# Banded attention: the second batch's node transposed beside the first one's, its norm and a mask copy placed behind unit step 48

**Profiler page.** The page is one execution under the profiler, slowest core; times in us unless marked ns, Lnnn a source line. Parts: engine busy times, 40 slices in busy tenths (PEclk is TensorE's granted clock), DMA queues, the critical chain, the costliest instruction groups (busy, mean ns, idle before and its releaser), DMA issues.

```text
span 3172.3 us, 71028 instructions
## 1 busy us (share of the span) xinstructions
PE 2903.2 (92%) x20799; PEld 1430.3 (45%) x20799; DVE 2417.1 (76%) x4401; ACT 2090.6 (66%) x4155; POOL 1538.9 (49%) x1714
## 2 busy tenths in 40 slices
PE   6759999999999999999666599999999999999993
PEld 4533444444444444443455334444444444444432
DVE  4558888888888888886476688888888888888852
ACT  2316777777777777776566367777777777777771
POOL 2134555555555555552576545555555555555515
PEclk9969999999999999999766699999999999999996
DMA  3134555555555555552011345555555555555522
GB/s 104 47 102 110 125 124 124 124 124 124 124 124 124 124 124 124 123 123 70 16 39 34 105 109 126 124 124 123 123 123 123 124 124 124 124 124 122 123 72 71
DMA packets 257430, 344.99 MB, mean 109 GB/s; under 512 B 63642, under 2 KB 208558, under 8 KB 238894
## 3 DMA queue, kind: packets, MB, share of 16 engines
q1 hardware_dynamic: 257326, 343.62, 45.0%
HBM read 220.25 MB, written 87.30 MB: 97 GB/s over the span
## 4 chain that ended last, share of the span: by engine, by line
PE 82%; POOL 5%; issue 4%; DVE 4%; ACT 2%; DMA 1%; SPq 1%; POOLq 0%; ACTq 0%; DVEq 0%
PE bank L1052 22%; PE bank L1071 22%; PE bank L1078 21%; PE bank L994 3%; PE bank L1014 3%; PE bank L1003 3%; PE bank L1028 3%; PE bank L1025 2%; DVE negm L1491 1%; POOL rstd L675 1%; ACT pt L1292 1%; POOL nodes L807 1%; PE bank L978 0%; SPq L456 0%; DVE arena L1528 0%
## 5 line engine op out<-in xcount | busy, mean ns | idle before, releaser
L1491 DVE TENSOR_REDUCE negm<-bank 128x1 f32<-128x512 f32 x3072 | 1906.7, 683 | 439.4 <-PE bank L1071 438.1
L1292 ACT ACTIVATE pt<-bank 128x512 f32<-128x512 f32 x3072 | 1667.7, 594 | 635.4 <-PE bank L1078 594.9
L1071 PE MATMUL bank<-arena 96*128 96x512 bf16 x3072 | 1180.6, 385 | 31.3 <-DVE negm L1491 26.6
L1078 PE MATMUL bank<-arena 99*128 99x512 bf16 x3072 | 1170.5, 382 | 11.0 <-ACT pt L1292 7.2
L1052 PE MATMUL bank<-pt,va 128*32 128x512 f32 x6144 | 768.2, 604 | 0.0
L745 POOL TENSOR_TENSOR qparts<-qh,unit 128x512 bf16<-128x512 f32 x96 | 99.9, 1041 | 985.9 <-ACT qh L1301 985.9
L1078 PEld LDWEIGHTS bank<-arena 99*128 99x128 bf16 x3072 | 297.7, 97 | 499.3 <-ACT pt L1292 378.4
L1071 PEld LDWEIGHTS bank<-arena 96*128 96x128 bf16 x3072 | 300.0, 98 | 471.1 <-issue 309.6
L1052 PEld LDWEIGHTS bank<-pt,va 128*32 128x32 f32 x6144 | 158.1, 109 | 291.7 <-issue 290.0
L758 POOL TENSOR_TENSOR o_low<-o_low,rcp_rows 128x512 f32<-128x512 f32 x96 | 122.8, 1279 | 97.7 <-DMA rcp_rows<-reciprocals_between 97.7
L994 PE MATMUL bank<-nodes,wqk 128*128 (+2 forms) x576 | 140.7, 329 | 16.3 <-DMA wqk<-projections 16.3
(11 more groups left out here) (169 smaller groups left out, 2799.9 us busy)
## 6 DMA issues: line engine op xcount, KB each, us to landing
arena<-parts_between SPq DMA_DIRECT2D x192, 384.0 KB, 5.6
arena<-parts_between SPq DMA_DIRECT2D x192, 256.0 KB, 5.9
parts_between<-qparts SPq DMA_DIRECT2D x96, 384.0 KB, 8.1
parts_between<-kparts SPq DMA_DIRECT2D x96, 384.0 KB, 2.5
xv<-nodes SPq DMA_DIRECT2D x102, 256.0 KB, 2.4
arena<-parts_between SPq DMA_DIRECT2D x192, 128.0 KB, 6.7
rcp_rows<-reciprocals_between SPq DMA_DIRECT2D x768, 32.0 KB, 1.8
wqk<-projections SPq DMA_DIRECT2D x96, 129.0 KB, 2.1
```

The source lines that it names most:

```text
L1071: mm(s_ring[((r * H + h) * C + c) % S_BANKS][:, :], stack_q[r][0:ROWS, h, c * P:(c + 1) * P], stack_k[r][0:ROWS, h, :], start=True, stop=T ...
L1078: mm(t_ring[c % T_BANKS][:, :], stack_k[tr_][0:ROWS + PARTS, th, c * P:(c + 1) * P], stack_q[tr_][0:ROWS + PARTS, th, :], start=True, stop ...
L1292: nc.scalar.activation(pt[:, keep(c, tr_, th), :], t_ring[c % T_BANKS][:, :], ACT.Exp, scale=float(DH) ** -0.5).then_inc(exp_done, 1)
L1491: nc.vector.tensor_reduce(out=negm[:, r, c, h:h + 1], in_=s_ring[((r * H + h) * C + c) % S_BANKS][:, :], op=ALU.max, axis=AX.X, negate=Tru ...
```

**Timings so far.**

| what | value |
|---|---|
| median of 3 runs | 3180.15 us (3174.51 to 3180.65) |
| the profiled execution's own time | 3174.11 us |
| its span | 3172.3 us |
| TensorE matmul busy | 2903.2 us, 92% |
| VectorE busy | 2417.1 us, 76% |
| ScalarE busy | 2090.6 us, 66% |
| GpSimd busy | 1538.9 us, 49% |
| mean granted TensorE clock | 0.945 |
| 1520 to 1540 us: PE, DVE, ACT, POOL busy of 20 us; granted clock | 14.75, 5.44, 5.92, 5.09; 0.82 |
| 1540 to 1560 us: the same | 8.01, 14.80, 7.55, 14.78; 0.50 |

**Reference program.**

```python
x = x + _L0_attn_a_ref(_layernorm(x), k, v, ...)
x = x + _L0_ffn_ref(_layernorm(x), ...)           # six nodes, its output normed with ln_g, ln_b
x = x + _L0_attn_b_ref(_layernorm(x), Wq, Wk, Wv, Wo, slopes)
x = x + _L0_ffn_ref(_layernorm(x), ...)

def _L0_attn_b_ref(x, Wq, Wk, Wv, Wo, slopes):    # banded attention
    q, k, v = projections of x, 16 heads of 8
    scores = einsum('bqhd,bkhd->bhqk', q, k) / sqrt(dk) + slopes * rel
    scores = where(abs(pos[:, None] - pos[None, :]) <= 16, scores, -inf)
    return einsum('bhqk,bkhd->bqhd', softmax(scores), v) @ Wo.T

def _L0_ffn_ref(inputs, ...):
    for c in range(6):
        nodes[c] = act_w[c] * mha(q, k, v) + q
    return _layernorm(nodes[5], ln_g, ln_b)
```

**Modification.** The transposes of the second batch's node (`node_to_tokens(1)`) stand right behind those of the first one's, after step 47, and go to bank 2 (of the first scores) instead of bank 4; the query projection of the first batch goes to bank 1 instead of bank 2. Its measuring and norm on VectorE stand after step 48, where they stood after step 49 behind the first maxima, and GpSimd's root for it moves likewise. Of the two mask copies one (`vbd[0]`) stands behind them, after a wait for the transposed scores of unit 46, and one (`vbd[1]`) stays.

```diff
--- before.py
+++ after.py
@@ -206,9 +206,9 @@
 
         bank = [ctx.enter_context(nc.psum_tensor(f"bank{i}", [P, S], F32)) for i in range(8)]
         o_bank, misc = bank[5:7], bank[7]
-        y_banks = [bank[0], bank[4]] + [misc] * (B - 2)
+        y_banks = [bank[0], bank[2]] + [misc] * (B - 2)
         xt_banks = [bank[1], bank[6]] + [misc] * (B - 2)
-        q_banks = [bank[2], bank[5]] + [bank[6]] * (B - 2)
+        q_banks = [bank[1], bank[5]] + [bank[6]] * (B - 2)
         k_banks = [bank[0], bank[6]] + [misc] * (B - 2)
         v_banks = [bank[6], bank[5]] + [bank[6]] * (B - 2)
         v_rests = [bank[5], bank[6]] + [misc] * (B - 2)
@@ -824,6 +824,7 @@
                 input_normalised(0)
 
             def second():
+                root("y", 1, 1e-6, 1)
                 pool.wait_ge(b_masks, 3)
                 spread_queries(0, 0)
                 spread_queries(0, 1)
@@ -831,8 +832,6 @@
             def head(b):
                 if live_b(b):
                     spread_values(b)
-                if b == 0:
-                    root("y", 1, 1e-6, 1)
                 if live_b(b + 1):
                     gain(b + 1)
                     input_normalised(b + 1)
@@ -1154,7 +1153,7 @@
                 last.then_inc(b_y, 1)
 
             def node_to_tokens(b):
-                at_least(pe, bv_out, b)
+                at_least(pe, bv_out, b if b > 1 else 0)
                 pe.wait_ge(node_ins[b % 3], landed(b, b % 3, 0))
                 to_width(tokens(ndb[b % 3][:, :]), y_banks[b]).then_inc(y_full, 1)
 
@@ -1166,6 +1165,7 @@
             def first():
                 pe.wait_ge(s_free, C * H * UNITS)
                 node_to_tokens(0)
+                node_to_tokens(1)
 
             def second():
                 turn_inputs(0)
@@ -1180,7 +1180,6 @@
                     pe.wait_ge(o_low_out, UNITS)
                     pe.wait_ge(o_high_out, UNITS)
                     project_values(0)
-                    node_to_tokens(1)
                 if live_b(b):
                     windowed_scores(b, 1)
                 if live_b(b - 1):
@@ -1615,11 +1614,7 @@
                 if live_b(b):
                     maxima(b, 0)
                 if b == 0:
-                    for v_ in vbd:
-                        nc.vector.tensor_copy(v_[:, :, QUAD * DB:VB],
-                                              head_parts.unsqueeze(1).to_broadcast([P, (BLOCKS + 1) * QUAD, QUAD])).then_inc(b_masks, 1)
-                    node_measured(1)
-                    gained(1)
+                    mask_columns(vbd[1])
                 if live_b(b - 1):
                     weighted(b - 1, 0)
                     turned(b - 1, 1)
@@ -1648,7 +1643,17 @@
                 if live_b(b + 2):
                     node_measured(b + 2)
 
-            after_first, in_between, after_second = banded_around((first, None, head, middle, tail))
+            def mask_columns(v_):
+                nc.vector.tensor_copy(v_[:, :, QUAD * DB:VB],
+                                      head_parts.unsqueeze(1).to_broadcast([P, (BLOCKS + 1) * QUAD, QUAD])).then_inc(b_masks, 1)
+
+            def second():
+                node_measured(1)
+                gained(1)
+                dve.wait_ge(t_full, C * H * (UNITS - 1))
+                mask_columns(vbd[0])
+
+            after_first, in_between, after_second = banded_around((first, second, head, middle, tail))
             ffn(0, after_first)
             in_between()
             dve_count[0] = n0 + 3 * B
```

**Outcome.** About level: a run takes 0.18% less time than it did.

The changed kernel took 3171.11 us, median of 11 runs (3166.95 to 3176.24), beside 3177.55 us for the kernel before in as many runs (3172.19 to 3183.53). The ratio is 0.9982, 95% interval 0.9974 to 0.9991: faster by about 6 us, between 2.9 and 8.3. The profiled execution has a span of 3165.1 us at a mean granted clock of 0.948 (before: 3172.3 us, 0.945).

A forecast was written before the change was run, and what follows sets the result against it. No engine was the limit between the long stages, but a VectorE-GpSimd-TensorE chain preparing the second batch's input. Terms: 3.4 - 0.6 = 2.8 us gained of 3180; the forecast given was 3176.5 us, range 3170 to 3182.

The forecast's parts named there:

- the gain start: Between the two long stages: GpSimd's gain starts once values are spread, at 1542.76 us instead of 1547.33, 4.57 us earlier.
- the work moved to be free: One mask copy and the second node's norm move to where VectorE waits, and should cost nothing there.
- little of the mask copy: Dropping one of two mask copies from the chain gains little: both together last as long as GpSimd's spreading, until about 1543.
- a second limit: On VectorE, TensorE's projections and the second scaling precede the statistics, which start at 1547.9 us, not 1546.7: 3.4 us earlier.
- 0.6 us for the four transposes moved into the drain: The second node's four transposes, now at about 1486 us on TensorE, take 0.6 us off the gain.
- the sum of 2.8 us: Whole kernel: 3.4 us from the earlier statistics less 0.6 for the transposes, 2.8 us gained of 3180, under 0.1%.
- its term for the statistics, 3.4 us: The second input's statistics on VectorE start 3.4 us earlier than before, and what follows shifts as a whole.
- The way feared: TensorE's clock stays at 0.50 over some 14 us more of banded-stage matmuls, costing about 7 us: 3187 us; slower 0.08.

**Why the prediction was right in kind and low in size.**

The main cause: with the second batch's node transposed and normed early, GpSimd's gain no longer waits for VectorE's norm. The second input's statistics (VectorE's first step of the norm of that batch's input) then start 12.16 us after VectorE's first scaling of the first batch's scores instead of 15.76 (11.26 and 15.70 in a second pair of traces), and the whole chain behind them moves up. This distance is called the interval here. With only the norm put back in its old place, the kernel took as long as before the change: ratio 1.000 (0.999 to 1.0009), against 0.9982 (0.9974 to 0.9991) and, run again, 0.9987 (0.9977 to 0.9997) with the change whole. The early norm is not enough by itself: with four transposes back at the old place on TensorE and the norm still early, the ratio was 1.0006 (0.9996 to 1.0015).

Point by point:

- The forecast had the gain start when GpSimd has spread the first batch's values. It did: this spreading ran from 1535.86 for 3.81 us, and the gain began at 1539.63 without a wait.
- It held the work moved to be free, as VectorE waits there. The norm stood behind 10.64 us of idle time, and the next work of VectorE was at 1515.83 us, 5.5 us after the mask copy.
- It expected little of the mask copy, since the copies last as long as the spreading beside them. With both copies back the interval was 12.16 us again. The one copy left took 2.79 us beside GpSimd, the one moved 0.29 us alone. The copy beside GpSimd began 1.19 us after the spreading and ended 0.17 us after it. This agrees with the Trainium skill, "SBUF — State Buffer", section "Who interferes with whom": whoever issues first of a VectorE copy in a two-port mode and a GpSimd instruction holds the shared port pair for its whole length.
- It named a second limit: the node of TensorE's projections and the second scaling come ahead of the statistics, so these would move up by 3.4 us and not by 4.6. They moved up by 3.6, right behind the scaling. With four transposes put back on TensorE the interval grew by 1.9 us (1.8 expected). Where the clock was up at the seam (one trace, granted 1.00 over the 64 matmuls ahead of the projections, against 0.50), the projections were sooner done, the gain was the later of the two after all, and 4.4 us came of it (15.70 to 11.26). A single figure for this term was too little: it was 3.6 or 4.4, by the clock that TensorE had there.
- It took 0.6 us for the four transposes moved into the drain. From the first node's transposes to the next exponential on ScalarE it was 0.91 us before and 1.35 after: 0.44.

So the sum of 2.8 us was low: its term for the statistics, 3.4 us, measured 3.6 and 4.4. By the period, from the first scaling of one batch to that of the next, the mean of two traces before (34.97 us) and of three of the faster kernels (31.15 us: the change twice, and the change with both copies back) gives 3.8 us, less 0.44 for the transposes: 3.4 us. That lies within both measured intervals of the time (2.9 to 8.3 us; about 1 to 7 in the second set), whose middles are 6 and 4 us.

The sum has nothing for the stretch ahead of the period, and the traces differ there too. From the first node's transposes to the first scaling it was 49.71 and 50.16 us before, and 47.40 to 48.92 in these three faster ones, though four transposes more stand in it. With four transposes merely added to the old kernel it was 49.83 us, and the kernel was not faster (1.0008, 0.9998 to 1.0018). Against the mean of these three without the early norm the stretch is 1.7 us shorter, and with the period the difference is 5.5 us, about what the times show. Whether the change brings these 1.7 us stays open. They go with bursts of value matmuls in the drain: one of three was slow in each of these three traces, two in each of the others named. But with the four transposes put back at the seam, which leaves the program up to there as the change has it, two were slow and the stretch took 51.07 us. With the norm put back, one was slow, the stretch took 48.29 us and the kernel still was not faster; that trace lost 1.4 us behind the seam to the lower clock, so it does not settle the question.

The forecast of 3176.5 us lies 3.65 us below the median of 3180.15 us that it started from, 0.85 more than its sum, for no reason given. In the fuller set of runs the kernel before has 3177.55 us, 2.6 less than that median. The measured 3171.11 us falls 1.1 us inside the lower end of the range: the gain was about twice the sum, and that the range still held it is in part luck.

The way feared, a clock that stays low longer, did not come with the change (TensorE's next values projection took 1.35 us at a granted clock of 1.00, as before it), but the runs show that it can take a gain of this size: in the trace with four transposes put back, 1.7 us of the interval were still saved, and all of it was given back before the next scaling, since TensorE's next values projection and those right behind it ran at a granted clock of 0.50. From that projection to the next scaling it took 8.59 us instead of 6.86.

**What to carry to other kernels.**

At a seam between two pipelines, look for work whose inputs are ready long before its place in the program, and move it to where its engine waits; then walk the chain once more for the next wait, which here (TensorE's projections ahead of the second scaling) was only about 1 us behind. Measure such a change in several traces, by the distance between two landmarks, one ahead of the first changed instruction and one well behind the last, where the next batch comes to the same point: spans scatter by more than the gain, and a gain at one landmark can be lost before the next. A short copy that runs beside GpSimd can cost what GpSimd's instruction still has to run, so moving it helps only if nothing else hides that time.

**What was not expected of the hardware.**

The same instructions of TensorE ran at other clocks from trace to trace. Of the three bursts of 16 value matmuls in the drain, one or two took 2.98 to 3.57 us, at a mean granted clock of 0.53 to 0.63, and the others 1.92, at 1.00. It was not always the same ones, with the same program up to there; between the bursts TensorE waits for ScalarE, 0.2 to 0.5 us at a time. At the seam, the 64 matmuls of the second half of the first scores took 3.69 us in seven traces, at 0.50, and 2.01 in one, at 1.00. Two levels of the clock, 0.50 and 1.00 of full speed, are enough to read these rows, if the bursts between 0.50 and 1.00 span a change of level. This agrees with the Trainium skill ("TensorE: Matmul & The Clock Gate", section "What's actually happening"): the array is at half rate or at full.

A mask copy of 0.29 us took 2.5 to 2.8 us when it began during GpSimd's spreading, and ended 0.2 us after that did. A second copy right behind it took 0.29 us when GpSimd was then idle, and 1.36 us when the gain followed at once (1540.52, 1.33 us): it ended 0.2 us after the gain's first instruction.
